# Graph kernel on 8 cores: row norms and variances on ScalarE, a new last row, x^T laid out by pieces, no matmuls ahead of the data

### What does this kernel compute?

```python
z_l, z_g, v = h @ W_lang.T, h @ W_grav.T, h @ W_V.T            # h = x, 1024 x 512
zn  = z_l / maximum(norm(z_l), EPS)
A_l = maximum(zn @ zn.T, 0) * not_eye
d2  = maximum(sq + sq.T - 2 * z_g @ z_g.T, 0)                  # sq = sum(z_g * z_g)
A_g = exp(-d2 / (2 * exp(log_sigma)**2)) * not_eye
K_l = row_stochastic(A_l * adj)                                # divide by max(row sum, EPS)
K_g = row_stochastic(A_g * adj)
K   = sigmoid(gate) * K_l + (1 - sigmoid(gate)) * K_g
out = (K @ v) @ W_O.T
y   = layernorm(x + out)                                       # eps 1e-5, no weights
```

### What does the change do?

- x^T lies in DRAM by pieces, each contiguous, instead of in one four-dimensional block.
- The 12 transposes of the identity that TensorE did before the first data are gone.
- The product of two scales (`fraw`) is computed on ScalarE, behind its first split of x, and no longer on VectorE ahead of the signal that x's scale is ready.
- `low_l_norms` moves from GpSimd to ScalarE.
- For rows 0 to 6 of the output, VectorE's residual also sums the row, and ScalarE squares the centred row with a running sum; VectorE's statistics for these rows are gone. GpSimd's small operations for them now stand before `split_low` and after `scale_low` of the next row.
- The last row is computed in 384 and 128 columns; epsilon is added into the statistics of the first part; the last normalisation is done by VectorE (second half) and ScalarE (first half, after VectorE has subtracted the mean), and each half is stored from a queue of its own.

Declarations of tiles and semaphores are left out.

```diff
@@ -332,6 +340,7 @@
         y_rows = y.rearrange("(t p) d -> t p d", p=P)
         halves_of_d = [slice(0, D // 2), slice(D // 2, D)]
+        last_parts = [slice(0, D - P), slice(D - P, D)]
         last_out = [banks[:, out_banks[LAST], :], banks[:, 0, :]]
@@ -374,10 +383,8 @@
                     store(r)
             for r in rest(normalise_in_row)[:-1]:
                 store(r)
-            for n, cols in enumerate(halves_of_d):
-                sp.wait_ge(y_half_ready, n + 1)
-                sp.dma_start(y_rows[LAST][:, cols], rows[:, LAST, cols]).then_inc(y_stored, DMA)
+            sp.wait_ge(y_half_ready, 1)
+            sp.dma_start(y_rows[LAST][:, halves_of_d[1]], rows[:, LAST, halves_of_d[1]]).then_inc(y_stored, DMA)
             sp.wait_ge(y_stored, DMA * (NT + 1))
@@ -527,7 +534,8 @@
                     pe.wait_ge(gram_drained[G], NT)
                     for part in range(2):
-                        out_product(i, last_out[part][:, 0:D // 2], halves_of_d[part])
+                        cols = last_parts[part]
+                        out_product(i, last_out[part][:, 0:cols.stop - cols.start], cols)
             def left_first_half():
                 for d in range(DC):
@@ -582,9 +590,6 @@
                 last.then_inc(top_spread, 1)
             pe.wait_ge(ident_ready, 1)
-            for n in range(WARM_UP):
-                nc.tensor.transpose(row_ps[0][:, n % (BANK // P) * P:(n % (BANK // P) + 1) * P], ident[:], ident[:])
             left_first_half()
             left_second_half()
             for n, (what, job) in enumerate(setup_jobs):
@@ -632,8 +637,11 @@
         @block.scalar
         def _(act):
             for n, (h, c0, c1) in enumerate(x_pieces):
-                nc.scalar.dma_start(xT32[:, h, c0:c1, :], xT[h, :, c0:c1, :]).then_inc(x_loaded[n], DMA)
+                start = (h * DC + c0) * P * BANK
+                piece = xT[start:start + (c1 - c0) * P * BANK].rearrange("(p c n) -> p c n", p=P, c=c1 - c0)
+                nc.scalar.dma_start(xT32[:, h, c0:c1, :], piece).then_inc(x_loaded[n], DMA)
             def split_x(h, c):
@@ -661,6 +669,9 @@
             for n, (what, job) in enumerate(setup_jobs):
                 if n < RAW:
                     split_x(1, n)
+                if n == 0:
+                    nc.scalar.activation(fraw[:], sx[:], ACT.Identity, scale=wscale[:, WL:WL + 1]).then_inc(fraw_ready, 1)
+                    act.wait_ge(fraw_ready, 1)
                 if what == "wvo":
                     act.wait_ge(proj_ready, n + 1)
                     nc.scalar.copy(w32[WVO][:, job, :], setup_bank(n)).then_inc(proj_hi, 1)
@@ -699,6 +710,12 @@
                 part = e_row[:, i % 2, 0:(LAST - i) * P]
                 nc.scalar.activation(part, part, ACT.Exp, scale=bc[:, 3:4]).then_inc(exp_done, 1)
+            def low_l_norms(i):
+                act.wait_ge(gram_drained[L], i + 2)
+                row = low_row(L, i)
+                nc.scalar.activation(row, row, ACT.Identity, scale=rn[:, i:i + 1]).then_inc(low_l_ready, 1)
             def scale_exponent(i):
                 act.wait_ge(coef_ready, i + 1)
@@ -734,6 +751,14 @@
                 for columns, run in low_columns(L, i):
                     last = nc.scalar.copy(kt_part(i, HI, columns), run)
                 last.then_inc(low_hi, 1)
+            def variance(i):
+                act.wait_ge(out_drained, i + 1)
+                nc.scalar.activation(nmean[:, i:i + 1], row_sum[:, i:i + 1], ACT.Identity, scale=-1.0 / D).then_inc(nmean_ready, 1)
+                act.wait_ge(nmean_ready, i + 1)
+                nc.scalar.activation(squares_of[:], rows[:, i, :], ACT.Square, bias=nmean[:, i:i + 1],
+                                     accum_out=square_sum[:, i:i + 1]).then_inc(variance_ready, 1)
             def normalise(i):
@@ -748,7 +773,10 @@
             diagonal_exponents()
             v_hi(2)
             exponent(0)
+            act.wait_ge(rn_ready, 1)
             for i in range(NT):
+                if i < LAST:
+                    low_l_norms(i)
                 if i < LAST:
                     scale_exponent(i)
                 if i + 1 < LAST:
@@ -767,9 +795,22 @@
                     low_column(i - 1)
                 for r in normalise_in_row[i]:
                     normalise(r)
+                for r in residual_in_row[i]:
+                    variance(r)
             low_column(LAST)
             for r in rest(normalise_in_row)[:-1]:
+                if r + 1 < LAST:
+                    variance(r + 1)
                 normalise(r)
+            act.wait_ge(last_centred, 1)
+            act.wait_ge(ln_ready, NT)
+            cols = halves_of_d[0]
+            nc.scalar.activation(rows[:, LAST, cols], rows[:, LAST, cols], ACT.Identity,
+                                 scale=lnp[:, LAST, 1:2]).then_inc(y_ready, 1)
+            act.wait_ge(y_ready, NT)
+            nc.scalar.dma_start(y_rows[LAST][:, cols], rows[:, LAST, cols]).then_inc(y_stored, DMA)
         @block.vector
         def _(dve):
@@ -860,8 +901,7 @@
             link(x_top_piece(DC + 1))
             highest(xmax[:], xpart[:])
             shared_top("x", xtop[:])
-            link(scale_from(sx[:], xtop[:], xtmp[:]))
-            nc.vector.tensor_tensor(fraw[:], wscale[:, WL:WL + 1], sx[:], ALU.mult).then_inc(scale_ready, 1)
+            scale_from(sx[:], xtop[:], xtmp[:]).then_inc(scale_ready, 1)
             dve.wait_ge(scale_ready, scales["x"])
             for n in range(RAW):
                 split_x(n)
@@ -1022,7 +1062,10 @@
             def scale_low(i):
-                dve.wait_ge(low_l_ready, i + 1)
+                if i == 0:
+                    dve.wait_ge(low_l_diag_ready, 1)
+                else:
+                    dve.wait_ge(low_l_ready, i)
                 dve.wait_ge(coef_b_ready, i + 1)
                 for t, run in low_columns(L, i):
                     factor = spread_ps[:, L * P:(L + 1) * P].unsqueeze(1).broadcast_to([P, t.stop - t.start, P])
@@ -1041,18 +1084,26 @@
                 parts = [(banks[:, out_banks[i], :], slice(0, D))]
                 if i == LAST:
-                    parts = [(last_out[n][:, 0:D // 2], halves_of_d[n]) for n in range(2)]
+                    parts = [(last_out[n][:, 0:cols.stop - cols.start], cols) for n, cols in enumerate(last_parts)]
                 if i == 0:
                     dve.wait_ge(rows_loaded, DMA)
                 for n, (src, cols) in enumerate(parts):
                     dve.wait_ge(out_ready, i + n + 1)
+                    if i < LAST:
+                        nc.vector.scalar_tensor_tensor(rows[:, i, cols], src, bc[:, 4:5], rows[:, i, cols], ALU.mult,
+                                                       ALU.add, accum_out=row_sum[:, i:i + 1]).then_inc(out_drained, 1)
+                        continue
                     nc.vector.scalar_tensor_tensor(rows[:, i, cols], src, bc[:, 4:5], rows[:, i, cols],
                                                    ALU.mult, ALU.add).then_inc(out_drained, 1)
                     dve.wait_ge(out_drained, i + n + 1)
-                    last = nc.vector.bn_stats(stats[:, i, n, :], rows[:, i, cols])
-                link(last)
-                moments = stats[:, i, 0:len(parts), :].rearrange("p n s -> p (n s)")
-                nc.vector.bn_aggr(mv[:, i, :], moments).then_inc(mv_ready, 1)
+                    last = nc.vector.bn_stats(stats[:, n, :], rows[:, i, cols])
+                    if n == 0:
+                        link(last)
+                        last = nc.vector.tensor_scalar(stats[:, 0, 2:3], stats[:, 0, 2:3], D * LN_EPS, None, ALU.add)
+                if i == LAST:
+                    link(last)
+                    nc.vector.bn_aggr(mv[:], stats[:].rearrange("p n s -> p (n s)")).then_inc(mv_ready, 1)
             dve.wait_ge(mask_ready, 1)
             factors()
@@ -1106,10 +1157,12 @@
             for r in rest(residual_in_row):
                 residual(r)
+            dve.wait_ge(mv_ready, 1)
+            nc.vector.tensor_scalar(rows[:, LAST, halves_of_d[0]], rows[:, LAST, halves_of_d[0]], mv[:, 0:1], None,
+                                    ALU.subtract).then_inc(last_centred, 1)
             dve.wait_ge(ln_ready, NT)
-            for cols in halves_of_d:
-                nc.vector.tensor_scalar(rows[:, LAST, cols], rows[:, LAST, cols], mv[:, LAST, 0:1], lnp[:, LAST, 1:2],
-                                        ALU.subtract, ALU.mult).then_inc(y_half_ready, 1)
+            nc.vector.tensor_scalar(rows[:, LAST, halves_of_d[1]], rows[:, LAST, halves_of_d[1]], mv[:, 0:1],
+                                    lnp[:, LAST, 1:2], ALU.subtract, ALU.mult).then_inc(y_half_ready, 1)
         @block.gpsimd
         def _(pool):
@@ -1162,15 +1215,12 @@
                 nc.gpsimd.tensor_tensor(rmask[:, row], mask_up(i).rearrange("p t q -> p (t q)"), rn_b[:, (i + 1) * P:],
                                         ALU.mult).then_inc(rmask_ready, 1)
-            def low_l_norms(i):
```

(64 more changed lines are left out.)

### Where does the old version spend its time?

The page is one execution under the profiler, slowest core; times in us unless marked ns, Lnnn a source line. Parts: engine busy times, 40 slices in busy tenths (PEclk is TensorE's granted clock), DMA queues, the critical chain, the costliest instruction groups (busy, mean ns, idle before and its releaser), DMA issues.

```text
span 194.9 us, 2800 instructions; the slowest of 8 cores (192.7 to 194.9 us)
## 1 busy us (share of the span) xinstructions
PE 179.5 (92%) x1050; PEld 98.0 (50%) x1050; DVE 148.1 (76%) x267; ACT 60.8 (31%) x100; POOL 97.2 (50%) x115
## 2 busy tenths in 40 slices
PE   5399969999999999999999999999999997998990
PEld 4144414443444479844665564545464653543570
DVE  0370789789793236999798989989999999969343
ACT  0200572781572214023205315151413133443310
POOL 1000795093000000035199958788685988898721
PEclk9999999999999999999999999999999999999999
DMA  6989989900000000000000221119911202011231
GB/s 83 275 291 227 229 348 370 309 25 0 2 0 3 0 0 3 0 3 2 0 0 3 47 47 37 25 22 167 330 29 27 44 13 67 14 54 59 76 140 54
DMA packets 13469, 16.69 MB, mean 86 GB/s; under 512 B 8336, under 2 KB 8592, under 8 KB 13328
## 3 DMA queue, kind: packets, MB, share of 16 engines
q1 hardware_dynamic: 11552, 12.32, 23.3%
q10 hardware_dynamic: 1904, 4.19, 7.1%
HBM read 12.58 MB, written 2.10 MB: 75 GB/s over the span
## 4 chain that ended last, share of the span: by engine, by line
PE 53%; DVE 30%; issue 6%; ACT 5%; DMA 4%; POOLq 0%; DVEq 0%; POOL 0%
PE banks L406 17%; PE banks L444 15%; PE banks L513 12%; PE banks L537 6%; DMA xT<-xT 4%; DVE wpart L791 3%; DVE k_row L1020 2%; DVE low_l L1029 2%; DVE xs L846 2%; ACT xs L641 1%; DVE zl L838 1%; DVE sq L926 1%; DVE xpart L791 1%; DVE wvo L830 1%; ACT wg L646 1%
## 5 line engine op out<-in xcount | busy, mean ns | idle before, releaser
L444 PE MATMUL banks<-zg 128*128 128x128 f16 (+3 forms) x216 | 25.0, 272 | 0.0
L444 PE MATMUL banks<-zl 128*128 128x128 f16 (+3 forms) x216 | 24.9, 272 | 0.0
L513 PE MATMUL banks<-vo,wg 128*128 128x512 f16 (+1 forms) x120 | 21.6, 336 | 0.7 <-issue 0.7
L513 PE MATMUL banks<-vo,wl 128*128 128x512 f16 x96 | 21.7, 379 | 0.5 <-DVE vo L936 0.5
L406 PE MATMUL banks<-wvo,xs 128*128 128x512 f16 x96 | 22.0, 379 | 0.1
L406 PE MATMUL banks<-xs,wg 128*128 128x512 f16 x96 | 21.0, 379 | 0.0
L1219 POOL TENSOR_TENSOR norm<-sq,half 128x8 f32<-128x8 f32 x1 | 1.7, 1667 | 38.6 <-DVE sq L926 38.6
L537 PE MATMUL banks<-xT,low_l 128*128 128x512 f32 x32 | 17.3, 698 | 3.4 <-DMA xT<-xT 3.4
L444 PEld LDWEIGHTS banks<-zl 128*128 128x128 f16 x216 | 16.3, 98 | 8.1
L444 PEld LDWEIGHTS banks<-zg 128*128 128x128 f16 x216 | 16.4, 100 | 7.2
L513 PEld LDWEIGHTS banks<-vo,wg 128*128 128x128 f16 x120 | 11.6, 98 | 9.2 <-issue 1.1
(11 more groups left out here) (146 smaller groups left out, 320.7 us busy)
## 6 DMA issues: line engine op xcount, KB each, us to landing
mask<-adj SPq DMA_DIRECT2D x1, 4096.0 KB, 23.0
xs<-x ACTq DMA_DIRECT2D x1, 2048.0 KB, 10.3
y<-xs SPq DMA_DIRECT2D x7, 256.0 KB, 2.1
low_l<-WlT SPq DMA_DIRECT2D x4, 256.0 KB, 8.5
xT<-xT ACTq DMA_DIRECT2D x4, 256.0 KB, 8.9
xT<-xT ACTq DMA_DIRECT2D x2, 512.0 KB, 10.3
low_l<-Wg_blocks SPq DMA_DIRECT2D x2, 512.0 KB, 4.4
low_l<-Wv SPq DMA_DIRECT2D x2, 512.0 KB, 9.8
```

What stands on the lines that cost most here:

```text
L444: last = nc.tensor.matmul(gram[k][:, place], z[k][:, l, c, tokens], z[k][:, r, c, others], start=(c == 0 and n == 0), stop=(c == DC - 1 an ...
L513: last = nc.tensor.matmul(out, left[:, a, j, :], vo[:, b, j, cols], start=(n == 0), stop=(n == len(passes) - 1))
```

### What were the times without the change?

| what | us |
|---|---|
| measured, median of 3 (lowest, highest) | 197.12 (196.13, 197.55) |
| the profiled execution's own time | 196.61 |
| its span, slowest core (cores 192.7 to 194.9) | 194.9 |
| TensorE busy | 179.5 (92%) |
| VectorE busy | 148.1 (76%) |
| GpSimd busy | 97.2 (50%) |
| ScalarE busy | 60.8 (31%) |
| last matmul ends, then the tail to the end of the span | 189.66, 5.2 |

### What was predicted before the run?

TensorE bounds from 38 us to the last matmul, so only gaps, start and tail can be won: 0.1 + 0.8 + 1.4 + 0.9 = 3.2 us, from 197.1 to 193.9 us, range 192.4 to 196.3.

### Did it help?

New time over old: 0.967, so faster.

The changed kernel takes 190.7 us (median of 4 runs, 190.25 to 190.93) against 197.3 us for the kernel before (median of 4 runs, 196.13 to 197.55). The ratio is 0.967, 95% interval 0.963 to 0.972: 6.6 us faster, about twice what was forecast. In some executions of these kernels a few cores show a granted clock near 0.85 and spans some 20 us longer; every time and ratio here is of executions without such cores.

The account below looks back on a forecast made before the run.

Parts of the forecast that it names:

- the middle: Rows 0 to 6: VectorE loses 0.70 us of statistics each, GpSimd the low-row scaling; 1.4 of 2.0 us of TensorE waits won.
- the product of scales: Chain before ScalarE's split of x: moving it off VectorE gives back 1.0 us, some lost again, 0.8 us net.
- the tail: After the last matmul: smaller last statistics and residual, no epsilon addition, closing operation on two engines; 0.9 us in all.
- x^T in contiguous pieces: Start of the kernel, loading x: contiguous pieces put at a gain of 0.1 us.
- The transposes: Start, TensorE before the first data: they bought nothing the trace shows, so their removal should cost nothing.
- The way to the other side: Last rows: ScalarE's squares force table reloads or delay exponentials, about 1 us a row, near 199 us; slower by over 1% 0.06.

### Why the time fell by twice the forecast

**The main cause.** The kernel went from 197.3 to 190.7 us, 6.6 us, in two main shares. One is the middle, where TensorE no longer waits for VectorE: with the scaling of the low rows on GpSimd, the statistics of rows 0 to 6 on VectorE and the old order of GpSimd's small operations all put back, the kernel took 193.7 us, 3.0 us more. The other is the layout of x^T: with the old layout alone put back it took 192.4 us, 1.7 us more. That leaves 6.6 - 3.0 - 1.7 = 1.9 us for the rest; the profiles give 0.7 us for the product of scales and 0.6 us for the tail, and 0.6 us has no place. In the mean of the eight cores' spans, which scatters less, the change is worth 7.1 us (194.1 to 187.0), the middle 3.4 and the layout 2.7 of it. The direction of the forecast was right and two of its terms were far too small.

**x^T in contiguous pieces, forecast 0.1 us, measured 1.7.** This is the step that failed worst, and the forecast gave no working for it. The profile before showed TensorE waiting for x's first piece (idle from 4.4 to 7.8 us on the slowest core), with the DMA engines busy for 0.6 and 0.9 of the first two slices. Read as a limit by bytes, that leaves nothing to win, as the bytes do not change. They were not the limit. A piece used to be rows of 2 KB, 8 KB apart in DRAM. In the first 4 us of loading the eight cores got 116 to 119 GB/s in the mean with that layout and 173 GB/s with contiguous pieces. On core 4 the share of busy DMA engines was 0.84 at 122 GB/s in the kernel before and 0.83 at 207 GB/s with pieces: that share counts time, not bytes. The first float32 matmul moved from 7.6 us in the mean of the cores to 5.4 us, and back to 7.7 us when only the layout was put back. The mean span of the cores grew by 2.7 us then, the slowest core's time by 1.7: with pieces the cores start further apart (4.3 to 6.7 us against 6.9 to 8.4), and the slowest is what counts. The Trainium skill, DMA: Bandwidth & Descriptors, Latency and other measured facts, reports copy rates that fall from 207 GB/s at a row pitch of 512 KiB to 103 GB/s at 4 MiB, and advises a padded pitch or tiles laid out contiguously. The advice agrees with this case's 1.7 us, at a pitch of 8 KB, far under those of the page; why the rate drops here no run shows.

**The product of two scales off VectorE, forecast 0.8 us net, 0.7 by the profiles.** It took 1.17 us on the chain for a single column of VectorE's. ScalarE's first split of x comes 1.19 us earlier behind the first maximum; 0.51 us is lost again before the first gram matmul, where TensorE's wait for VectorE's drain of z_l still stands (0.79 us on the slowest core, 0.66 before); where the rest of it goes no run isolates. The profiles bear this step out; no run put it back alone.

**The middle, forecast 1.4 us, measured 3.0.** The forecast was that VectorE and GpSimd were late in the last rows and made TensorE wait in short gaps, and that was right. The size was wrong for three reasons. First, I counted two gaps of 2.0 us idle and took 70% of that; there were 2.5 us in three gaps. The third, in the kernel before, core 2:

```profile
136.81 1.47 PE L513 MATMUL banks<-vo,wl 128*128 128x512 f16 x6 [0.49 <-DVE vo L936]
```

TensorE waits there for VectorE to drain a bank of v. Second, all of them closed. Third, a gap costs more than its idle time. Matmuls are pipelined: without a gap the next one starts 0.11 to 0.22 us after the start of the one before, well before that one ends. So the gap of 0.49 us put 0.82 us between two starts instead of 0.16, and 2.5 us less idle shortened the stretch by 3.3 us. Each gap followed a part of its own. With the scaling of the low rows back on GpSimd alone, the wait of 0.49 us for the bank came back on all cores. With the statistics back on VectorE alone, the wait for the coefficients came back on six of eight cores, up to 1.37 us, and with both back it was 1.4 us on all eight. And the 0.66 us ahead of the last 72 matmuls came back only when, on top of both, GpSimd's small operations stood again ahead of its scaling of the low columns: VectorE's addition waited for that scaling, the residual stood behind the addition, and TensorE needed the bank that the residual frees. In the kernel before, core 2:

```profile
174.05 1.27 POOL L1190 TENSOR_TENSOR low_g_late<-low_g_late,coef_b 128x512 f32<-128x512 f32 x1
...
175.42 1.56 DVE L1037 TENSOR_TENSOR low_l<-low_l,xT 128x512 f32<-128x512 f32 x1 [1.43 <-POOL low_g_late L1190]
...
178.22 0.74 DVE L1049 SCALAR_TENSOR_TENSOR xs<-banks,bc,xs 128x512 f32<-128x512 f32 x1
```

I had put that last gap down to the residual running late, without the order on GpSimd ahead of it.

**The tail, forecast 0.9 us, measured 0.6.** Residual and statistics of the last part, up to the aggregated result, shrank from 1.20 to 0.93 us, and the addition of epsilon with its wait went (0.28 us). The closing operation on two engines saved 0.17 us only (0.74 to 0.57 us), as ScalarE needs 0.51 us for its half where VectorE needs 0.41. The power grew from 0.55 to 0.71 us beside VectorE's subtraction.

**The transposes, forecast to be worth nothing.** They have no part in when the first matmul starts: with them put back it began at 5.2 us in the mean, against 5.4 without. But that they are worth nothing the runs do not bear out. With them put back the half-speed stretch was 3.5 us in the mean of six cores against 4.3, the mean span of 34 cores was 186.2 us against 187.0, and the single time had of it was 189.77 us against 190.25 at the least. With the old layout, the kernel without them took 11.3 us from the first matmul to the one that spreads the first maximum, the kernel before, with them, 10.6. Their removal may have cost some 0.5 to 0.9 us; with a single time this stays open. The forecast read the trace of a kernel with the transposes, which cannot tell how long the half-speed stretch is without them.

**The way to the other side** was that squares among ScalarE's exponentials would force function table reloads and end near 199 us. The trace of the changed kernel has a single table load, 1.28 us at 4.23 us, ahead of exponentials, scalings and squares alike, and ScalarE was busy for 38% of the span. The Trainium skill, ScalarE: Activation LUTs, Table sets: the hidden batching unit, says that cheap functions, identity and copy among them, come along in every set. The trace agrees for these two, and shows the same for the square.

### What carries over to other kernels?

A high share of busy DMA engines at the start is not proof that bytes are the limit: compare GB/s in that stretch with the best that the same profile shows (core 4 here: 122 GB/s in the first 4 us, 220 GB/s in the next 4, at shares of 0.84 and 0.81), and if the source rows are strided, try them contiguous. When an engine waits in short gaps, list all of them and follow each to its own producer, since a relief of one engine closes only the gaps that this engine causes, and an instruction's place in another engine's order can be the whole cause of one. In a kernel judged by its slowest core, read landmarks and the mean span of all cores as well: the scaling of the low rows put back on GpSimd lengthened the middle by 0.8 us on seven of eight cores and the mean span by 0.5 us, and did nothing that the median time could show. What a trace shows beside an operation, as a half-speed stretch that came in spite of the transposes, is not what it would show without it; put such an operation back alone, and often enough.

### What did the runs show of the hardware?

- With x^T in pieces, in the profile of the changed kernel, one core of each pair (0,1), (2,3), (4,5), (6,7) began at 4.3 to 4.4 us and its neighbour at 6.0 to 6.7 us. In the profiles of the other kernels with pieces the two of a pair lay 0.3 to 2.4 us apart. With the old layout the eight began between 6.8 and 8.8 us.
- The first float32 matmuls ran at half pace, 0.86 us each, for 2.7 to 6.1 us after the first one in all kernels, then at 0.43 us each, differing from core to core in one and the same run. In the kernel before, the granted clock of cores 1, 3, 4 and 7 reads 0.50 from 9 to 11 us; on cores 0, 2, 5 and 6 it reads 1.00 there, though the starts of their weight loads are 0.86 us apart for most of it just the same. The start times of the weight loads show the pace; the recorded clock does not always.
- In the kernel before, a VectorE product of two single columns took 1.17 us at 24.59 us, behind operations on one column that took 0.17 us each; GpSimd was working on weights at that time. Whether that is the reason no run shows.
